# A 64-image vision tower: context and router rows transposed and multiplied in fp32, the norms' means taken out through the weights, 70-row transposes, another order of work on four engines

## What was changed

The output projection and the router logits no longer use split fp16 halves: the context rows `cn` (with a column of ones for the bias) and the residual rows in `rec` are transposed in fp32 (four transposes) and multiplied in fp32 (two products per row tile) against fp32 weights `wf32`. QKV keeps the split, with the high half made straight from `hx` by ScalarE with the norm's scale, and the low half by VectorE. The subtraction of the norms' means is left out of the rows; instead, ahead of the loop, each column of the QKV and router weights has its mean taken off. The router scales the logits by 1/std and adds the bias in a new VectorE step `logits`. Transposes of the second row tile take 70 rows instead of 128. The order of the calls in the lists of TensorE, VectorE, ScalarE and GpSimd is changed. The weights' loads go to the two places that use them, and the buffers' memsets follow.

```diff
...
@@ -120,16 +121,19 @@
         rec = sb("rec", [P, 2, 2, REC])
         wstage = sb("wstage", [P, 3, NW])
         wst = sb("wst", [P, 4, NW], F16)
-        st = {n: sb(n, [P, 2, 2, 256], F16) for n in ("s1", "s2", "s3")}
-        tt = {n: sb(n, [P, 1 + (n == "t1"), 4, 256], F16) for n in ("t1", "t2", "t3")}
+        s1 = sb("s1", [P, 2, 2, 256], F16)
+        t1 = sb("t1", [P, 2, 4, 256], F16)
+        t2 = sb("t2", [P, 2, 256])
+        t3 = sb("t3", [P, 2, 256])
         trih = sb("trih", [P, P], F16)
         mvs = sb("mvs", [P, 2, 2, 6])
         mv = sb("mv", [P, 2, 2, 2])
         mve = sb("mve", [P, 2, 2])
         rstd1 = sb("rstd1", [P, 2])
-        hn = sb("hn", [P, 2, D])
-        xn = sb("xn", [P, 2, D])
-        cn = sb("cn", [P, 2, D])
+        wf32 = sb("wf32", [P, 2, NF])
+        bsb = sb("bsb", [P, EXPERTS])
+        lgs = sb("lgs", [P, 2, EXPERTS])
+        cn = sb("cn", [P, 2, D + 1])
         rc = sb("rc", [P, 2, HEADS])
         ra = sb("ra", [P, 2, 2 * D])
         rb = sb("rb", [P, 2, 2 * D])
...
@@ -413,20 +414,17 @@
                             pool.indirect_dma_start(records, bass.IndirectOffsetOnAxis(ap=idx[:, p, t:t + 1], axis=0), rec[:, p, t, :],
                                                     None, bounds_check=EXPERTS * REGION - 1, oob_is_err=False).then_inc(S[f"sc_done{p}"], 16)
 
+                rstd_1()
                 pixels_low()
-                rstd_1()
                 rstd_2()
                 numbers()
-                low(on_a, "t1", "s1", a, hn, "ln1_hn")
-                low(on_d, "t3", "s3", d, xn, "xn")
+                pixels()
+                rotated_low(0)
+                rotated_low(1)
+                counted()
+                maxima_low()
                 no_maxima()
-                pixels()
-                low(on_c, "t2", "s2", c, cn, "cn")
-                rotated_low(0)
-                counted()
-                rotated_low(1)
                 rstd_0()
-                maxima_low()
                 noted()
                 scattered()
             run_images(pool, step)
@@ -450,18 +448,33 @@
                         wait(act, S["sqs"], s + 1)
                         act.activation(xsq[:, :, 0:PATCHES], xb[:, 1 - p, :, 0:PATCHES], ACT.Square).then_inc(S["sq"], 1)
 
-                def high(on, name, x, n, src, rows):
-                    if on:
-                        act.wait_ge(S[rows], 2 * (n + 1))
-                        wait(act, S[name + "_ps"], n)
-                        act.activation(st[x][:, :, 0, 0:D], src[:, :, :], ACT.Copy).then_inc(S[x + "_hi"], 1)
-                        act.activation(st[x][:, :, 1, D:256], src[:, :, P:D], ACT.Copy).then_inc(S[x + "_hi"], 1)
-
-                def turned(on, name, n, q, half, used, times):
-                    if on:
-                        act.wait_ge(S[name + "_ps"], n + 1)
-                        wait(act, S[used], times)
-                        act.activation(tt[name][:, q, :, 0:TOK], half[:, :, 0:TOK], ACT.Copy).then_inc(S[name + "_cp"], 1)
+                def scaled_high():
+                    if on_a:
+                        act.wait_ge(S["ln1_rstd"], a + 1)
+                        act.wait_ge(S["ho"], 2 * (a + 1))
+                        wait(act, S["t1_ps"], a)
+                        for t in range(2):
+                            act.activation(s1[:, t, 0, 0:D], hx[:, p, t, :], ACT.Copy, scale=rstd1[:, t:t + 1]).then_inc(S["s1_hi"], 1)
+                        act.wait_ge(S["s1_hi"], 3 * a + 2)
+                        act.activation(s1[:, :, 1, D:256], s1[:, :, 0, P:D], ACT.Copy).then_inc(S["s1_hi"], 1)
+
+                def arrived():
+                    if on_a:
+                        act.wait_ge(S["t1_ps"], a + 1)
+                        wait(act, S["v_ps"], a - 1)
+                        act.activation(t1[:, p, :, 0:TOK], half6[:, :, 0:TOK], ACT.Copy).then_inc(S["t1_cp"], 1)
+
+                def turned():
+                    if on_d:
+                        act.wait_ge(S["t3_ps"], d + 1)
+                        wait(act, S["lg_ps"], d)
+                        act.activation(t3[:, :, 0:TOK], full7[:, :, 0:TOK], ACT.Copy).then_inc(S["t3_cp"], 1)
+
+                def context_turned():
+                    if on_c:
+                        act.wait_ge(S["t2_ps"], c + 1)
+                        wait(act, S["wo_ps"], c)
+                        act.activation(t2[:, :, 0:TOK], full7[:, :, 0:TOK], ACT.Copy).then_inc(S["t2_cp"], 1)
 
                 def exps(u):
                     if on_c:
@@ -517,35 +530,33 @@
 
                 square()
                 pixels_high()
+                values()
                 keys(0)
-                values()
                 exps(0)
                 exps(1)
-                keys(1)
                 exps(2)
                 exps(3)
+                keys(1)
                 exps(4)
                 exps(5)
+                scaled_high()
                 exps(6)
                 exps(7)
                 context(0)
                 exps(8)
                 exps(9)
-                high(on_a, "t1", "s1", a, hn, "ln1_hn")
-                context(1)
+                arrived()
                 exps(10)
                 exps(11)
-                high(on_d, "t3", "s3", d, xn, "xn")
+                context(1)
+                turned()
+                rotated(0)
                 context(2)
-                turned(on_a, "t1", a, p, half6, "v_ps", a - 1)
-                rotated(0)
-                turned(on_d, "t3", d, 0, half7, "lg_ps", d)
+                chances()
                 again(0)
-                high(on_c, "t2", "s2", c, cn, "cn")
                 rotated(1)
                 again(1)
-                chances()
-                turned(on_c, "t2", c, 0, half7, "wo_ps", c)
+                context_turned()
                 maxima_high()
             run_images(act, step)
 
@@ -566,31 +577,36 @@
                 last = pe.matmul(ps[:, 7, 0:D], ones[0:KP, :], wf[:, k, 0:D], start=(k == 0), stop=(k == KT - 1))
             last.then_inc(S["gs"], 1)
 
+            pe.wait_ge(S["ws_in"], 16 * 5)
+            pe.wait_ge(S["wf_in"], 16 * 6)
+            sums = [(ps[:, 0, 0:288], wstage, 0, 288), (ps[:, 1, 0:288], wstage, 288, 576), (ps[:, 2, 0:EXPERTS], wf32, D, NF)]
+            for o, w, c, e in sums:
+                pe.matmul(o, ones[:, :], w[:, 0, c:e], start=True, stop=False)
+                pe.matmul(o, ones[0:64, :], w[0:64, 1, c:e], start=False, stop=True).then_inc(S["wsum"], 1)
+
             pe.wait_ge(S["mem"], 1)
             pe.wait_ge(S["wst"], 9)
             pe.wait_ge(S["ones"], 4)
             pe.wait_ge(S["rows"], 1)
 
-            def turn(name, half):
-
-
-                a = st[name]
-                for t in range(2):
-                    for c, src in enumerate((a[:, t, 0, 0:P], a[:, t, 1, 0:P], a[:, t, 1, P:256], a[:, t, 0, P:256])):
-                        last = pe.transpose(half[:, c, t * P:(t + 1) * P], src, idh[:, :])
+            def turn_full(x, end):
+
+                for t, n in enumerate((P, REST2)):
+                    pe.transpose(full7[:, 0, t * P:t * P + n], x[0:n, t, 0:P], ident[0:n, 0:n])
+                    last = pe.transpose(full7[0:end - P, 1, t * P:t * P + n], x[0:n, t, P:end], ident[0:n, 0:n])
                 return last
 
-            def stacked(o, x, q, t, c, n):
+            def stacked(o, q, t, c, n):
 
                 for i, (a, w) in enumerate(((0, 0), (0, 1), (1, 0), (2, 2), (3, 3))):
-                    last = pe.matmul(o, tt[x][:, q, a, t * P:(t + 1) * P], wst[:, w, c:c + n], start=(i == 0), stop=(i == 4))
+                    last = pe.matmul(o, t1[:, q, a, t * P:(t + 1) * P], wst[:, w, c:c + n], start=(i == 0), stop=(i == 4))
                 return last
 
             def pairs(q, w, u, half):
                 for i in range(3):
                     h = HEADS * w + 2 * (3 * u + i)
-                    for t in range(2):
-                        last = pe.transpose(half[:, i, t * P:(t + 1) * P], qks[:, q, t, h:h + 2, :, :].rearrange("p h s r -> p (h s r)"), idh[:, :])
+                    for t, n in enumerate((P, REST2)):
+                        last = pe.transpose(half[:, i, t * P:t * P + n], qks[0:n, q, t, h:h + 2, :, :].rearrange("p h s r -> p (h s r)"), idh[0:n, 0:n])
                 return last
 
             def step(s, p, half):
@@ -664,16 +680,18 @@
 
                 def context_turned():
                     if on_c:
-                        pe.wait_ge(S["s2_lo"], c + 1)
+                        pe.wait_ge(S["cn"], 2 * (c + 1))
                         wait(pe, S["t3_cp"], c)
-                        turn("s2", half7).then_inc(S["t2_ps"], 1)
+                        turn_full(cn, D + 1).then_inc(S["t2_ps"], 1)
 
                 def context_out():
                     if on_c:
                         pe.wait_ge(S["t2_cp"], c + 1)
                         pe.wait_ge(S["cn"], 2 * (c + 1))
                         for t in range(2):
```

(179 more changed lines are left out.)

3 lines of the change are left out of this document (1 added, 2 removed).

## The program it belongs to

```python
h = _L0_tok_ref(x, ln_gamma, ln_beta, W, b)                  # 64 x 196 x 192
h = concatenate([broadcast(cls_tok), h], axis=1)             # 64 x 197 x 192
h = h + _L0_attn_ref(_layernorm(h), W_qkv, b_qkv, W_out, b_out)
h = h + _L0_ffn_ref(_layernorm(h), switch_w, switch_b, w1, b1, w2, b2)

# _layernorm:  (x - mean) / sqrt(var + eps)
# attention:   qkv = x @ W_qkv + b_qkv; rotary on q and k; softmax(q k' / 4) v; ctx @ W_out + b_out
# experts:     probs = softmax(x @ switch_w + switch_b); route = argmax, rank within the expert by probability
#              y = gelu(x @ w1[e] + b1[e]) @ w2[e] + b2[e] where rank < capacity, else x; out = y * prob_max
```

## Where the time went without the edit

| | us |
|---|---|
| median of 3 runs | 2094.7 (2090.09 to 2096.64) |
| time of the profiled execution | 2093.88 |
| its span | 2092.0 |

### Profiler output for the unedited kernel

One profiled execution on the slowest core, in us unless ns is written; L12 is line 12 of the kernel. 1 busy time (PEld: TensorE's weight loads), 2 busy tenths in 40 slices (PEclk: granted clock), 3 DMA queues, 4 the chain that ended last, 5 costly groups with the idle time before them and its releaser, 6 DMA issues.

```text
span 2092.0 us, 69232 instructions
## 1 busy us (share of the span) xinstructions
PE 1754.9 (84%) x20250; PEld 1407.3 (67%) x20251; DVE 1640.9 (78%) x4629; ACT 1403.1 (67%) x2916; POOL 1501.9 (72%) x2439
## 2 busy tenths in 40 slices
PE   2479999999899998999999999999812289999998
PEld 2367767767677776676776776766511178999997
DVE  4469889898898888988988889888728856666664
ACT  0157777777777777777777777777622267777775
POOL 4457877777777777777777777777447567777775
PEclk9699999999999999999999999999955589999999
DMA  6112222221221222212212222121033221111110
GB/s 136 35 45 63 49 64 53 49 67 46 56 60 46 64 52 52 65 46 57 60 46 68 48 53 63 46 61 30 17 94 100 83 59 60 54 52 53 52 56 25
DMA packets 129572, 119.43 MB, mean 57 GB/s; under 512 B 11137, under 2 KB 123109, under 8 KB 129387
## 3 DMA queue, kind: packets, MB, share of 16 engines
q1 hardware_dynamic: 117124, 97.41, 19.9%
q0 software_dynamic: 12384, 21.21, 2.8%
HBM read 87.45 MB, written 35.59 MB: 59 GB/s over the span
## 4 chain that ended last, share of the span: by engine, by line
PE 49%; DVE 18%; issue 14%; ACT 8%; POOL 7%; DMA 2%; DVEq 1%; POOLq 1%; SPq 0%; ACTq 0%
PE ps L1370 9%; PE ps L1386 8%; PE ps L610 8%; PE ps L586 5%; PE ps L593 5%; PE ps L637 4%; DVE mx L939 4%; PE ps L652 3%; POOL s L314 3%; PE ps L716 3%; ACT xsq L451 2%; ACT kms L484 2%; POOL qks L384 1%; DVE rb L945 1%; DMA gb<-in_gr_dram 1%
## 5 line engine op out<-in xcount | busy, mean ns | idle before, releaser
L939 DVE TENSOR_REDUCE mx<-ps 128x2 f32<-128x394 f32 x768 | 417.8, 559 | 41.0 <-PE ps L716 40.6
L471 ACT ACTIVATE pt<-ps 128x394 f32<-128x394 f32 x768 | 341.1, 497 | 46.6 <-PE ps L637 42.1
L610 PE MATMUL ps<-wfs,xs 121*128 121x193 f16 x3072 | 305.4, 250 | 17.7 <-DVE xs L893 15.7
L586 PE MATMUL ps<-wst,t 128*128 128x192 f16 (+2 forms) x2560 | 281.1, 248 | 32.7 <-ACT t L464 28.5
L610 PEld LDWEIGHTS ps<-wfs,xs 121*128 121x128 f16 x3072 | 262.6, 99 | 32.3 <-issue 19.0
L586 PEld LDWEIGHTS ps<-wst,t 128*128 128x128 f16 x2560 | 187.3, 98 | 82.0 <-ACT t L464 35.0
L716 PE MATMUL ps<-kms,qt 128*128 128x394 f16 x768 | 235.4, 332 | 6.6 <-DVE mx L939 4.4
L1495 DVE TENSOR_TENSOR hl<-hf,hh 128x512 f16<-128x512 f32 x171 | 118.8, 695 | 147.2 <-ACT hh L1292 147.2
L593 PE MATMUL ps<-idh,qks 128*128 128x128 f16 x2304 | 181.3, 221 | 62.6 <-POOL qks L376 34.3
L637 PE MATMUL ps<-q2t,kms 128*128 128x197 f16 x1536 | 225.4, 249 | 4.3 <-ACT pt L471 1.4
L464 ACT ACTIVATE t<-ps 128x788 f16<-128x788 f16 x192 | 159.4, 830 | 89.5 <-PE ps L580 89.4
(11 more groups left out here) (222 smaller groups left out, 4359.4 us busy)
## 6 DMA issues: line engine op xcount, KB each, us to landing
xb<-in_xt_dram SPq DMA_DIRECT2D x64, 741.1 KB
xr<-records SPq DMA_DIRECT2D x57, 196.0 KB, 2.5
hp<-hx SPq DMA_DIRECT2D x64, 96.0 KB
hr<-hp SPq DMA_DIRECT2D x64, 96.0 KB
f<-in_L_ffn_w_dram SPq DMA_DIRECT2D x8, 576.0 KB
wr<-in_wr_dram SPq DMA_DIRECT2D x1, 3630.0 KB
hp<-hx SPq DMA_DIRECT2D x64, 51.0 KB
hr<-hp SPq DMA_DIRECT2D x64, 51.0 KB
```

What stands on the lines that cost most here:

```text
L471: act.activation(pt[:, kt, 2 * g:2 * g + 2, :].rearrange("p c n -> p (c n)"), ps[:, 2 + u % 2, 0:2 * TOK], ACT.Exp, scale=HD ** -0.5).then ...
L586: last = pe.matmul(o, tt[x][:, q, a, t * P:(t + 1) * P], wst[:, w, c:c + n], start=(i == 0), stop=(i == 4))
L610: last = pe.matmul(ps[:, 6, t * 256:t * 256 + D + 1], xs[:, a, k, t * P:(t + 1) * P], wfs[:, w, k, :], start=(k == 0 and j == 0), stop=(k ...
L939: dve.tensor_reduce(mx[:, q, 2 * g:2 * g + 2], ps[:, u % 2, 0:2 * TOK].rearrange("p (b n) -> p b n", b=2), AX.X, ALU.max).then_inc(S["s_ma ...
```

## Expected

The prediction took TensorE to pace the image loop, with waits at fixed places. From 2094.7 us it took 85 for waits, added 22 for TensorE's work and 4 for centring, giving 2036 us, range 1980 to 2086.

## On the chip

Faster: a run takes 2.8% less time than it did.

The kernel after takes 2036.4 us in the median (2033.0 to 2039.2, 4 runs) against 2095.1 us before in the same comparison: a ratio of 0.9723, interval 0.9699 to 0.9747.

The account below looks back on a forecast made before the run.

Parts of the forecast that it names:

- The step that gave the gain to the order alone: Image loop: the new call order should remove most of TensorE's 85 us of waits; GpSimd and ScalarE merely get slack.
- TensorE sets the pace with short handovers.: Image loop: TensorE, busy 422.9 of 460 us, paces it at 21.8 us per image.
- The order pays: most of the 85 us of waits should go.: Image loop: moving the last embedding part, squares and prefix later closes most TensorE waits, priced at -85 us.
- Three waits: TensorE's waits for GpSimd's low maxima (34.3 us), ScalarE's copy of turned rows (28.5) and GpSimd's low rows (21.9).
- GpSimd and ScalarE get slack.: Image loop: three GpSimd subtractions (1.29, 1.09, 0.93 us) and about 2.2 us of ScalarE go per image.
- The work of TensorE: Image loop: TensorE gets no lighter, net +0.35 us per image, or 22 us over 64 images.
- The output products: Output projection: four fp32 products priced at 1.3 us against 1.00 us for ten fp16 ones, entered as +0.5 us.
- The logits: Router: eight fp32 logit records should cost about 0.5 us more than ten fp16 ones.
- The shorter transposes: TensorE's transposes in the image loop: give back about 0.65 us per image.
- Centring ahead of the loop: Ahead of the image loop: centring adds about 4 us.
- The strongest way to the other side: Image loop: fp32 costs a full 1 us per image, transposes return nothing, late squares open a wait: 2130 us.
- The new wait: Image loop: in the adverse case, late squares make the next image's rows wait about 0.9 us.

## Review

### Why the prediction's time was right and its reasons only in part

The time was forecast at 2036 us and measured at 2036.4 us. The sum holds because its errors cancel. The step that gave the gain to the order alone failed: freed ScalarE time is needed too.

**The main cause.** The kernel became 59 us faster because TensorE no longer waits in the image loop: its idle time per image fell from 1.75 to 0.22 us, 96 us over 63 steps, while its busy time rose from 19.90 to 20.29 us, 25 us. The waits closed because ScalarE has less to do among and behind the exponentials (busy for 14.9 instead of 16.7 us per image), and because the new order places the calls so that this freed time counts. That each half is needed is shown by itself. With dead ScalarE copies of the old shapes put back near their old places, in the new order, ScalarE was busy for 16.6 us per image again and the kernel took 2101.3 us: the whole gain gone. With the tail and head of a step put back to the old order, on the new data path, it took 2204.7 us, and 2136.2 us without a collision of VectorE with GpSimd that this order brings. With all of the new data path in the old order it took 2227.4 us, a collision and a lower clock in some steps included. Whether the whole new order would pay on the old data path was not run.

**"TensorE sets the pace with short handovers."** Right, and more so after. Its share of the chain that ended last went from 49% to 83%. With four fp32 products per image issued twice the kernel took 61 us more, and its step grew by 1.08 us for 1.31 us of added work.

**"The order pays: most of the 85 us of waits should go."** The size is right, as TensorE's waits fell by 96 us. The reason given, that the last embedding part now stands between the last maximum and the next query transposes, is only half of it, and this is the step that failed. On the new data path that order is worth some 100 us (2136.2 against 2036.4 us, the collision set apart). With the same order of the step's tail alone on the old data path the kernel took 2092.7 us against 2095.5 (ratio 0.9991, 0.9982 to 1.0001). The wait for the turned context's copy went (the waits ahead of the stacked products fell from 32.7 to 5.8 us in all), and the wait ahead of the query and key transposes grew by 25 us, as ScalarE's copies of the keys then came late. Part of that may be the edit's own, as it also puts ScalarE's copy of the values, 0.37 us from its start to that of the next, ahead of the first keys. Three waits were added up as a sum that a reorder closes; the run with dead ScalarE copies shows that the engine that is waited for must also have the time.

**"GpSimd and ScalarE get slack."** Told as if it were worth nothing. For GpSimd this is right: with its three subtractions put back as dead work the kernel took 2034.3 us. For ScalarE it is wrong by the whole gain. Busy shares did not tell the two apart: before the change ScalarE was busy in 354 and GpSimd in 358 of 460 us. What tells them apart, as I read the traces, is the place. ScalarE's list holds the exponentials and the copies that empty TensorE's PSUM banks, so a call ahead of them can delay TensorE (with the dead copies TensorE waited 7.9 us in 22 images for a copy out of PSUM that it didn't wait for without them); GpSimd's subtractions stood where its later results had over 3 us to spare (in the trace after it waits 3.4 us per step for ScalarE's rotated halves).

**The work of TensorE.** Forecast at +22 us, measured at about +25, from terms that were off. The output products cost 0.55 us more per image (0.5 forecast). The logits cost 0.85 us more (0.5 forecast): eight records, with 184 to 191 ns of fp32 weight load each, for eight columns. The shorter transposes were to give 0.65 us back and gave 0.11 to 0.17: with 128 rows again the kernel took 2043.6 us, 7.2 us more, and a step grew by 0.17 us. The two fp32 turns take 0.50 us each where eight fp16 transposes took 0.61, which gives 0.22 back. These terms come to about +1.0 us per image, and the busy time grew by 0.39. The rest is luck as far as the prediction goes. A part of it is that groups without waits between them overlap: with the old tail and head put back, the same work kept TensorE busy for 20.6 instead of 20.29 us. The remaining 0.3 us are not explained.

The Trainium skill, page "FP8 and Floating Point Precision", section "TensorE Precision Notes", states that true fp32 takes four passes through the array. The trace agrees: each product shows as two records, each 0.08 to 0.10 us longer than an fp16 one of the same 192 columns (325 and 346 against 246 ns), and two records take 0.33 us back to back, where four fp16 products at 0.08 us give 0.32.

**Centring ahead of the loop.** Forecast at 4 us; the first embedding product starts 1.0 us later and the first scatter 3.9 us later. How much of the latter is centring isn't isolated.

**Missing from the prediction.** The expert stage, whose code is unchanged, took 7.3 us longer (400.9 against 393.6 us). It is told below. It was made up for by waits that fell by more than forecast (96 against 85 us), which is luck.

**The strongest way to the other side** was a full 1 us per image of fp32 products and weight loads with nothing back from the transposes, and a new wait behind the late squares. The first half came near: output products and logits cost 1.40 us more and the shorter transposes gave little, but TensorE's busy time grew by 0.39 us only. The new wait did not come: TensorE is idle for 0.22 us per image in all.

### What to carry to other kernels

Where a kernel runs in a fixed order on several engines, a lighter data path or a part of a better order may have no worth of its own. Here the lighter path alone cost 132 us, the new tail alone gave 3 us, within the noise, and path and whole order together gave 59. Price an engine's freed time by its place: put the old work back as dead instructions on spare tiles and see whether the time moves. When a reorder is to close a wait, look also at the next call that waits for the same busy engine, and at what that engine does just before it.

### What the runs showed of the hardware

**VectorE and GpSimd wait for each other, and who waits can turn.** A VectorE add with two fp32 inputs from SBUF (0.55 us alone) and GpSimd's fp32 add of 121x784 (1.84 us alone) ran one behind the other when they met. Started within 0.03 us of each other, in one kernel VectorE took 2.23 us and GpSimd 1.84, in another VectorE 0.55 and GpSimd 2.28. Moving the VectorE add two calls ahead saved 68 us of 2205. The Trainium skill, page "SBUF — State Buffer", section "Who interferes with whom", describes this as an exclusive lock on a shared pair of ports, held for the whole instruction, in which issue order decides who blocks. The trace agrees with the full block: 2.23 and 2.28 us are close to the 2.39 us of both lengths together. Where the starts lie clearly apart, the order agrees as well: in the new data path with the old order GpSimd's add started 0.55 us ahead of VectorE's subtraction of 121x784, which then took 2.13 instead of 0.94 us, and before the change VectorE's started 0.26 us first and GpSimd's add took 2.50 us. At a tie the records don't tell: in the two traces above GpSimd's record starts 0.03 us first, and once VectorE pays and once GpSimd.

**The expert stage came in lengths some 7 us apart.** It took 393.6, 393.3 and 393.6 us in the kernels whose instruction queue moved 35 packets (before, the old data path with the new tail, the products issued twice), 399.5 to 401.0 us in the six with 43, and 406.1 and 407.3 us in the two with 52. The page's queue line, after:

```profile
q8 instruction: 43, 0.70, 0.2%
```

The trace after shows the pause in one place, where TensorE sat idle for 4.3 us, released by nothing that the profile shows ("issue"), and was then granted the lower clock, 1.2 GHz, for almost all of the 5 us from 1831 (a mean of 0.53):

```profile
1821.00:1826.00 5.00, 5.00 (x56) 4.54 (x53) 2.61 (x7) 4.73 (x9) 3.66 (x7) 1.00 0.26 75
1826.00:1831.00 5.00, 0.74 (x8) 0.72 (x8) 2.45 (x7) 0.00 (x0) 3.75 (x9) 0.78 0.21 50
1831.00:1836.00 5.00, 5.00 (x28) 3.50 (x26) 0.69 (x1) 2.09 (x5) 1.99 (x8) 0.53 0.30 85
1836.00:1841.00 5.00, 5.00 (x61) 4.85 (x60) 3.06 (x7) 3.00 (x5) 0.00 (x0) 1.00 0.00 0
```

The waits of TensorE in this stage fit in all eleven kernels: the three with 35 packets have no such pause, the six with 43 have one of 4.2 to 4.5 us, and the two with 52 have two, 8.8 and 9.1 us together, all at the same transposes. That the pause is a fetch of instructions is argued from this and not shown; no run changed the code's size alone. It does mean that differences of about 7 us between these kernels say nothing of the loop.

**The clock can fall behind short waits, and need not.** In the new data path with the old order, the waits of TensorE at the head of a step were followed by about 3 us at 1.2 GHz in two of the four steps looked at, every second one, where ten products took 1.79 instead of 0.99 us. In the steps between, TensorE was busy for 0.67 and 0.60 us and for 0.55 and 0.71 us in the two microseconds of the same waits, and the granted clock stayed 1.00. Before the change TensorE was busy in 2.91 of the 4 us around these waits (809 to 813 us), at 1.00 too. What sets them apart is not shown.

What stays open: what the whole new order is worth on the old data path, which of the three ScalarE pairs costs most, how much of the gain the chain over GpSimd's low halves would have held apart from its load, and where the fifth of the doubled products was absorbed.
